# Moving the output projection, the queries and the second layer norm's means among the groups of an attention unit

### What is the reference?

```python
h  = layernorm(x)                       # no affine part, eps 1e-5
q  = (h @ Wq.T)  -> 8 heads x 256       # Wq [2048, 1024]
kv = h @ Wkv_down.T                     # latent, 64 wide
k, v = kv @ Wk_up.T, kv @ Wv_up.T       # 8 heads x 256
att = softmax(q k^T / 16) v
x  = x + att @ Wo.T
h  = layernorm(x)
x  = x + (silu(h @ wg.T) * (h @ wu.T)) @ wd.T   # wg, wu, wd = int / 127
```

### What does the change do?

Units of the steady state (u from 4 on) are rearranged. The queries go from groups 0 and 1 (2 and 6 of 8 channel chunks) to groups 0, 1 and 3 (2, 4, 2), and VectorE reads them in group 4 instead of 2. In p = 0 the two projections go from groups 4 to 7, half of one in each, to groups 6 and 7, a whole one in each. In p = 1 and 2 three projections go from groups 3 to 7 to groups 4 to 7; in p = 0, 1 and 2 the last residual addition of a unit goes to the start of the next one. In p = 3 the mean goes from groups 3 and 4 to 4 and 5, and the mean square from 5 and 6 to 6 and 7, and from M1 (which held the mean) to M0. The variance is then formed by VectorE at the start of the next unit, and ScalarE's logarithm and exponential for the reciprocal root (rstd) go from before the last exponential of unit p = 3 to before the seventh exponential of the next p = 0, or, for the last such block, behind all exponentials. No matmul, vector instruction or transfer is added or removed.

```diff
--- before.py
+++ after.py
@@ -460,37 +460,41 @@
                 w = tb * NCH
                 for g in range(8):
                     attend(u, g)
-                    if g in (0, 1) and u + 1 < NU:
+                    if g in (0, 1, 3) and u + 1 < NU:
                         if p == 0:
                             e.wait_ge(v_msb, NPAIR)
+                            e.wait_ge(v_var, NTB + tb)
                         else:
-                            e.wait_ge(v_wo, w + 3 * p - 1)
-                        queries(u + 1, M0, (0, 2)[g], (2, 8)[g])
-                    if p == 0 and g in (4, 5):
-                        e.wait_ge(v_var, NTB + tb)
-                        project(tb, 0, M1, 2 * g - 8, 2 * g - 6)
-                    if p == 0 and g in (6, 7):
+                            e.wait_ge(v_wo, w + (0, 2, 4, 7)[p])
+                        queries(u + 1, M0, {0: 0, 1: 2, 3: 6}[g], {0: 2, 1: 6, 3: 8}[g])
+                    if p == 0 and g == 6:
+                        project(tb, 0, M1)
+                    if p == 0 and g == 7:
                         e.wait_ge(v_qp, u + 2)
-                        project(tb, 1, M0, 2 * g - 12, 2 * g - 10)
+                        project(tb, 1, M0)
                     if p in (1, 2):
                         o = 3 * p - 1
-                        if g == 3:
-                            e.wait_ge(v_wo, w + o)
-                            project(tb, o, M1)
-                        if g in (4, 5):
+                        if g == 4:
+                            e.wait_ge(v_wo, w + o - 1)
+                            project(tb, o, M1, 0, 3)
+                        if g == 5:
+                            project(tb, o, M1, 3, 4)
                             e.wait_ge(v_qp, u + 2)
-                            project(tb, o + 1, M0, 2 * g - 8, 2 * g - 6)
-                        if g in (6, 7):
+                            project(tb, o + 1, M0, 0, 2)
+                        if g == 6:
+                            project(tb, o + 1, M0, 2, 4)
+                        if g == 7:
                             e.wait_ge(v_wo, w + o + 1)
-                            project(tb, o + 2, M1, 2 * g - 12, 2 * g - 10)
-                    if p == 3 and g in (3, 4):
+                            project(tb, o + 2, M1)
+                    if p == 3 and g in (4, 5):
                         e.wait_ge(v_wo, w + NCH)
                         e.wait_ge(g_xb, w + NCH)
-                        mean(NTB + tb, M1, 4 * g - 12, 4 * g - 8)
-                    if p == 3 and g in (5, 6):
-                        e.wait_ge(v_mean, tb + 1)
+                        mean(NTB + tb, M1, 4 * g - 16, 4 * g - 12)
+                    if p == 3 and g in (6, 7):
+                        if u + 1 < NU:
+                            e.wait_ge(v_qp, u + 2)
                         e.wait_ge(g_sq, w + NCH)
-                        mean_sq(NTB + tb, M1, SQ2, 4 * g - 20, 4 * g - 16)
+                        mean_sq(NTB + tb, M0, SQ2, 4 * g - 24, 4 * g - 20)
 
             def gate_up(n):
                 c, tb = FFN_UNITS[n]
@@ -597,9 +601,10 @@
                     rstd(tb + 1)
             for s in range(NKC, NSTEP):
                 u, kc = s // NKC, s % NKC
-                if u >= NPAIR and u % NPAIR == NPAIR - 1 and kc == 15:
-                    rstd(NTB + u // NPAIR - 1)
+                if u >= 2 * NPAIR and u % NPAIR == 0 and kc == 6:
+                    rstd(NTB + u // NPAIR - 2)
                 expo(s)
+            rstd(2 * NTB - 2)
 
             def silu(n):
                 e.wait_ge(p_gate, n + 1)
@@ -779,6 +784,10 @@
             for u in range(1, NU):
                 tb, p = u // NPAIR - 1, u % NPAIR
                 for g in range(8):
+                    if g == 0 and p == 0 and tb > 0:
+                        second_var(tb - 1, M0)
+                    if g == 0 and p == 1 and tb >= 0:
+                        residual(tb, 1, M0)
                     pair_sum(u * 8 + g - 1)
                     if g == 0:
                         sums(u - 1)
@@ -799,29 +808,29 @@
                         if p == 3 and g in (6, 7):
                             fold_o(g - 4)
                     else:
-                        if g == 2 and u + 1 < NU:
+                        if g == 4 and u + 1 < NU:
                             queries(u + 1, M0)
                         if p == 0:
                             if g == 5 and tb > 0:
                                 second_centre(tb - 1)
-                            if g == 6:
-                                residual(tb, 0, M1)
                             if g == 7:
                                 if tb > 0:
                                     second_norm(tb - 1)
-                                residual(tb, 1, M0)
+                                residual(tb, 0, M1)
                         if p in (1, 2):
                             o = 3 * p - 1
-                            if g == 4:
+                            if p == 2 and g == 0:
+                                residual(tb, 4, M1)
+                            if g == 6:
                                 residual(tb, o, M1)
-                            if g == 6:
+                            if g == 7:
                                 residual(tb, o + 1, M0)
-                            if g == 7:
-                                residual(tb, o + 2, M1)
-                        if p == 3 and g == 5:
+                        if p == 3 and g == 0:
+                            residual(tb, 7, M1)
+                        if p == 3 and g == 6:
                             second_mean(tb, M1)
-                        if p == 3 and g == 7:
-                            second_var(tb, M1)
+
+            second_var(NTB - 2, M0)
             pair_sum(NSTEP // 2 - 1)
 
             def hidden(n):
```

### What did one profiled run look like?

How to read it: one execution, slowest core, us unless ns; L and a number is a source line. 1 busy time by engine, 2 the same in 40 slices (tenths; PEclk the granted TensorE clock), 3 DMA queues, 4 the chain that set the end, 5 groups by cost and what they waited for, 6 DMA issues and landing times.

```text
span 883.6 us, 14041 instructions; the slowest of 8 cores (879.9 to 883.6 us)
## 1 busy us (share of the span) xinstructions
PE 813.4 (92%) x4600; PEld 344.9 (39%) x4600; DVE 377.0 (43%) x480; ACT 327.8 (37%) x388; POOL 102.1 (12%) x152
## 2 busy tenths in 40 slices
PE   7788887887987788899999999999999999999998
PEld 3333332332332233344444444444444444444443
DVE  2475765885776677575121121222221211212222
ACT  1467887876787688523111111000011111110000
POOL 7000001220140033002100000000200000000000
PEclk9799999998899899999999999999999999999999
DMA  8999921000000002107712122000382212001223
GB/s 125 162 173 204 250 70 57 2 1 1 1 2 1 1 1 25 26 1 111 126 27 48 27 47 47 1 1 1 45 135 36 47 25 48 1 1 48 96 95 143
DMA packets 25762, 49.91 MB, mean 56 GB/s; under 512 B 1760, under 2 KB 5856, under 8 KB 25696
## 3 DMA queue, kind: packets, MB, share of 16 engines
q0 software_dynamic: 17264, 32.25, 23.5%
q1 hardware_dynamic: 8432, 16.78, 5.7%
HBM read 72.88 MB, written 8.39 MB: 92 GB/s over the span
## 4 chain that ended last, share of the span: by engine, by line
PE 73%; ACT 8%; issue 8%; DVE 8%; DMA 2%; POOL 0%; ACTq 0%; DVEq 0%; POOLq 0%
PE pm L554 19%; PE ps L508 13%; PE ps L513 13%; ACT att L584 8%; PE pu L508 6%; PE pu L513 6%; PE ps L344 4%; PE pu L359 3%; PE pm L380 3%; PE pm L331 2%; DMA xr<-wq 2%; DVE hid L743 2%; PE pu L370 1%; DVE pr L721 1%; PE pm L247 1%
## 5 line engine op out<-in xcount | busy, mean ns | idle before, releaser
L584 ACT ACTIVATE att<-ps 128x1024 bf16<-128x1024 f32 x256 | 245.1, 1025 | 83.7 <-PE ps L344 68.4
L554 PE MATMUL pm<-hid,att 128*128 128x512 bf16 x768 | 166.1, 379 | 2.4 <-DVE hid L833 2.4
L610 ACT ACTIVATE kva<-ps 128x512 bf16<-128x512 f32 x64 | 38.1, 597 | 249.0 <-PE ps L508 249.0
L344 PE MATMUL ps<-att,kva 64*128 64x512 bf16 x512 | 94.0, 395 | 31.7 <-ACT att L584 26.9
L833 DVE SCALAR_TENSOR_TENSOR hid<-ps,kva 128x512 bf16<-128x512 f32 x64 | 44.1, 691 | 159.4 <-PE ps L513 159.4
L554 PEld LDWEIGHTS pm<-hid,att 128*128 128x128 bf16 x768 | 75.0, 98 | 93.4 <-issue 3.3
L865 DVE TENSOR_TENSOR xr<-pm,xr 128x512 f32<-128x512 f32 x64 | 44.2, 691 | 124.2 <-PE pm L554 124.2
L359 PE MATMUL pu<-att,kvt 128*64 128x512 bf16 x512 | 79.2, 400 | 2.3 <-ACT att L584 2.2
L721 DVE TENSOR_TENSOR pr<-att 128x1024 bf16<-128x1024 bf16 x85 | 61.7, 729 | 35.9 <-ACT att L584 35.5
L344 PEld LDWEIGHTS ps<-att,kva 64*128 64x128 bf16 x512 | 25.6, 94 | 106.9 <-issue 106.2
L508 PE MATMUL ps<-xh,wgu 128*128 128x512 bf16 x256 | 61.7, 385 | 0.0
(11 more groups left out here) (99 smaller groups left out, 713.4 us busy)
## 6 DMA issues: line engine op xcount, KB each, us to landing
xr<-x SPq DMA_DIRECT2D x4, 2048.0 KB, 18.1
out<-xr SPq DMA_DIRECT2D x7, 1024.0 KB, 4.4
att<-wd POOLq DMA_DIRECT2D x24, 256.0 KB, 12.5
xh<-x POOLq DMA_DIRECT2D x4, 1024.0 KB, 25.6
xr<-wq POOLq DMA_DIRECT2D x8, 512.0 KB, 41.4
hid<-wo POOLq DMA_DIRECT2D x8, 512.0 KB, 66.8
wgu<-wg POOLq DMA_DIRECT2D x12, 256.0 KB, 5.0
wgu<-wu POOLq DMA_DIRECT2D x12, 256.0 KB, 5.7
```

Source lines behind the costliest of these rows:

```text
L344: m = e.matmul(PS[s % 2][:, hd * 512:(hd + 1) * 512], kva[hd * 64:hd * 64 + 64, kc * 128:(kc + 1) * 128], QP[u % 2][hd * 64:hd * 64 + 64, ...
L554: m = e.matmul((M0, M1)[i % 2], WD[:, c * 1024 + o * 128:c * 1024 + (o + 1) * 128], hid_at(c, tb), start=(c == 0), stop=(c == NHALF - 1))
L584: e.activation(PT[s % NP], PS[s % 2], AF.Exp, scale=SC_ATTN).then_inc(a_exp, 1)
L610: e.activation(SILU[n % 4], GU[n % 3][0], AF.Silu, scale=INV127).then_inc(a_silu, 1)
```

### How long did it take before?

| what | value |
|---|---|
| median of 3 runs | 887.86 us |
| the profiled execution: its own time | 885.19 us |
| the profiled execution: span on its slowest core | 883.6 us |
| TensorE matmuls, busy | 813.4 us (92%) |
| VectorE busy | 377.0 us (43%) |
| ScalarE busy | 327.8 us (37%) |
| GpSimd busy | 102.1 us (12%) |
| exponentials (128x1024), count and mean | 256, 1025 ns |
| chain that ended last | PE 73%, ACT 8%, issue 8%, DVE 8%, DMA 2% |

### Faster or slower?

The kernel now needs 2.5% less time.

The changed kernel takes 864.0 us (median of 4 runs), against 886.78 us for the kernel before in the same comparison: a ratio of 0.9746 with a 95% interval of 0.9723 to 0.9769, that is about 22.5 us. The profiled execution has a span of 862.8 us, 20.8 us less than before.

A forecast was written before the change was run, and what follows sets the result against it. The prediction took ScalarE's exponentials to set attention's pace, with TensorE losing time where fillers hold back scores. Waits of 8.8, 4.5 and 5 us sum to 18.3 us: 887.9 - 18.3 = 869.5 us, range 859 to 883 us.

The forecast's parts named there:

- The projection's wait for the attended product: First projection of p = 0 waits for the previous unit's attended product; moved to group 6, all 8.8 us should go.
- The mean square's wait for M1 to be copied: In p = 3, the mean square waits 4.5 us in all for M1's copy; in M0 this should go.
- The scores' wait behind the logarithm: Scores behind the reciprocal root wait 2.17 us, plain groups about 0.5; about 1.7 us go per block, 5 us in three.
- The two terms of the layer norm: Mean square's wait for M1's copy (4.5 us) and scores' wait behind the reciprocal root (5 us), together 9.5 us.
- Units p = 1 and 2 "should not move": Attention units p = 1 and 2 keep their work, so their length was claimed not to change.
- A full VectorE in p = 0: About 17 us of VectorE work in p = 0 delays queries and exponentials; time stays about 889 us (within 2%: 0.45).
- 16 times 1.025 us: From unit 4 to attention's end, ScalarE's exponentials set the pace: 16 of 1.025 us, 16.4 us a unit.
- The length of a unit p = 0: From starts of group 1's large query piece, p = 0 takes 22.9 us, 5.2 us over the plain p = 2.
- the upper bound of the gain: Excess of p = 3 and p = 0 over a plain unit: 9.8 us per token block, some 29 us for three.

### Why was the prediction right, and which of its terms were mis-sized?

The forecast was 869.5 us (18.3 us less; 887.9 - 18.3 is 869.6), in a range of 859 to 883 us, with a chance of 0.51 for faster by over 2%. Measured were 864.0 us and a ratio of 0.9746, 22.5 us less. The main cause is the one it named: in two units of every four (p = 0, the first, and p = 3, the last of a token block) TensorE waited up to 3.1 us before a filler or a score whose input was not yet there, so that ScalarE's exponentials had no scores; behind each of its six waits of 2.2 to 3.1 us it then worked at the lower of its clocks for a while. With the projections of p = 0 moved and the second layer norm rearranged, and the rest of the kernel as before, 25.0 us went; the new order within the other units took some of it back.

- **The projection's wait for the attended product, put at 8.8 us.** Moving the projections of p = 0 alone to groups 6 and 7 brought 9.0 us. The size agrees, but partly by luck: some slow clock went with the wait, and 2.7 us came back as waits of the next queries for the last residual (4.1 us in all against 1.4).
- **The mean square's wait for M1 to be copied, put at 4.5 us.** Written to M0, the other half of the tile, and nothing else changed, it brought 5.8 us, with an interval of 4.6 to 7.8 us, and the profile has no such wait left. The Trainium skill (Perfetto Trace Analysis, Optimizing Tensor Performance, Matmuls) advises to rotate independent groups of matmuls through different PSUM banks, so that one is read out while the next is filled; this run agrees, with its 5.8 us, as far as the two halves M0 and M1 are such banks.
- **The scores' wait behind the logarithm, put at 5 us.** Moving the logarithm and the exponential alone brought 6.7 us. The two terms of the layer norm, 9.5 us in the forecast, brought 14.9 us with the whole rearrangement of the layer norm: this is the mis-sized step. What was missing in it is in part the clock, which rose in two units p = 0 from 0.82 and 0.86 to 1.00 and 0.92, and in part the projection's wait, which fell from 8.8 to 6.7 us by this change too. How the rest divides was not tried.
- **The granted clock was not in the sum.** In the kernel before, the units p = 0 behind the waits had a granted clock of 0.82 and 0.86, with four matmuls in 1.07 us instead of 0.60; after the change it is 1.00. With every wait kept, and the long ones only filled by useless matmuls, the kernel took 878.5 us, 7.2 us less than before. If the parts add, the waits themselves are 25.0 - 7.2 = 17.8 us (an estimate from the two runs), close to the 18.3 us of the forecast. That the sum lay within 4.2 us of the measured gain is helped by luck: it left out 7.2 us of clock on the one side and some 3 us lost in p = 1 and 2 on the other (18.3 + 7.2 - 3.2 = 22.3 us, if the parts add).
- **Units p = 1 and 2 "should not move" was wrong.** They got 4.5 us longer in the trace, and the profile names it: the projection waits 4.8 us in six units for VectorE to copy the queries out of M0, a copy that was put two groups later, behind the attended product. With the old order of queries and of these units' projections the kernel took 860.8 us, and the wait was gone. So this part of the change costs about 3 us by the medians (864.0 - 860.8, from two comparisons whose intervals overlap).
- **A full VectorE in p = 0,** the way in which the forecast saw the gain lost, delays little: in p = 0 it is busy 16.3 of 19.3 us, and the queries behind it wait 2.1 us in all, 1.4 us before. With the projections moved alone they waited 4.1 us.
- **ScalarE does not set the pace alone,** as the forecast had it from 16 times 1.025 us. Exponentials that follow one another overlap (four take 3.77 us), and a plain unit of 17.7 us holds 15.2 us of ScalarE and 15.7 us of TensorE: neither fills the unit, and each waits for the other (in that unit ScalarE 0.44 to 0.87 us, TensorE 0.46 to 0.52 us at a time).
- **The length of a unit p = 0, put at 22.9 us,** was taken from two views; within the timeline alone it is 22.7 us (289.43 to 312.15). It bears on the upper bound of the gain only.

The sum over the trace closes. The three p = 0 units get 4.15, 4.06 and 4.51 us shorter, the p = 3 units 4.85, 4.04 and, up to the first feed-forward product, 3.7 us. The six units p = 1 and 2 get 4.5 us longer, which leaves 20.7 us. The first feed-forward product, which ran at the lower clock before (3.12 against 1.90 us), brings 1.2 us, and the rearranged stretch begins 1.2 us later. Unrounded that makes 20.8 us, the difference of the two spans.

### What carries over to other kernels?

Where an engine takes its work in program order, as TensorE's matmuls here, put a filler behind the point where its input is long done, and look at what its output buffer waits for as well: a copy moved behind slower vector work made a new wait of 0.8 us per unit here. Price a wait of TensorE with the slow stretch that follows it: look at the granted clock of the stretch and at the time of equal matmuls before and behind the wait. And take a change of several parts to pieces, since here one of them cost about 3 us inside a gain of 22.5 us.

### What did the runs show of the hardware that was not expected?

Behind waits of 2.2 to 3.1 us TensorE was at half pace (1.07 instead of 0.60 us for four matmuls) for some 3 to 6 us. The same wait need not bring the same clock: behind the same wait of 1.51 us eight matmuls took 1.05 us in the kernel before, and 1.92 us in the kernel in which only the logarithm was moved. In that kernel TensorE fell to half pace once more, four matmuls in 1.06 us, where no wait just before was longer than 0.99 us.

The logarithm and the exponential between two attention exponentials cost ScalarE only their own time. ScalarE's timeline in the changed kernel, 270 to 315 us:

```profile
277.44 1.94 ACT L588 ACTIVATE att<-ps 128x1024 bf16<-128x1024 f32 x2 [0.44 <-PE ps L344]
279.26 0.63 ACT L579 ACTIVATE var<-var 128x512 f32<-128x512 f32 x1
279.99 0.63 ACT L581 ACTIVATE rb<-var 128x512 bf16<-128x512 f32 x1
280.52 7.53 ACT L588 ACTIVATE att<-ps 128x1024 bf16<-128x1024 f32 x8
```

From the logarithm's start to the next exponential it is 1.26 us, with no gap for a change of function. The Trainium skill (ScalarE: Activation LUTs, Table sets: the hidden batching unit) says that one set of tables holds both functions; this trace agrees, with the 1.26 us.
